# V stored at once, w2 behind the keys, four quads ahead, queries in units of two tiles

### What does this kernel compute?

```python
x = x + einsum('bct,bcd->bdt', x, w0[subjects])            # layer 0
q, k, v = x @ Wq.T, x @ Wk.T, x @ Wv.T                     # layer 1: 8 query heads, 4 key heads of 32
q, k = rope(rms(q, q_scale), pos), rope(rms(k, k_scale), pos)
k_blocks[blk, :, off], v_blocks[blk, :, off] = k, v        # the paged cache takes the new tokens
allowed = (kpos <= pos) & (kpos > pos - 128)               # over 257 blocks of 16 positions
p = softmax(where(allowed, q @ k_all.T * SCALE, -inf))
x = x + (p @ v_all) @ Wo.T
x = x + einsum('bct,bcd->bdt', x, w2[conditions])          # layer 2
x = x + x @ W.T + (x @ A[idx].T) @ Bm[idx].T * scaling[idx]  # layer 3
```

### What does the change do?

- SyncE stores values and keys to `kv_tok` ahead of w2's way through HBM, which now comes last.
- GpSimd gathers the quads of four tiles ahead of the overlays instead of two, and w2 after the first two; four quads, not six, are left between the overlays. It also makes the queries' cosine and sine tables and the masks of the first two tiles.
- Queries are squared, rotated and normalised in four units of two tiles instead of two of four. The first unit is done ahead of the loop, the others in turns 0, 1 to 2, and 3 to 4; each is transposed in turns 1, 3 and 5, and ScalarE moves all of them out of PSUM, VectorE none.
- All eight `x0_rows` run ahead of `x0_mixed`, over four PSUM banks; w2bd is copied behind them.

```diff
+NQ = 4
+QT_AT = (1, 3, 5)
...
+        def unit_tiles(n):
+            return half_of(n) if n < 2 else slice(2 * (n - 2), 2 * (n - 2) + 2)
...
-            sp.wait_ge(S["w2i"], 1)
-            for h in range(HPG):
-                sp.dma_start(w2_b[h].rearrange("c m d -> m c d"),
-                             w2r[16 * h:16 * h + 16, :].rearrange("m (c d) -> m c d", c=T)).then_inc(S["w2s"], 16)
             sp.wait_ge(S["bndg"], 16)
             sp.dma_start(kv_tok[B * T:B * T + P, :], bnd[:, :]).then_inc(S["kvs"], 16)
-            sp.wait_ge(S["w2s"], 16 * HPG)
-            for b in range(BPT):
-                sp.dma_start(w2d[32 * b:32 * b + 32, :, :], w2_b[b // HPG]).then_inc(S["w2dl"], 16)
+            tok_rows = kv_tok[0:B * T, :].rearrange("(i p) c -> p i c", p=P)
             sp.wait_ge(S["msd"], 3)
-            tok_rows = kv_tok[0:B * T, :].rearrange("(i p) c -> p i c", p=P)
             for half in range(2):
                 sp.wait_ge(S["ve"], HT * (half + 1))
                 sp.dma_start(tok_rows[:, half_of(half), VAT:ROW], kvn[:, half_of(half), VAT:ROW]).then_inc(S["kvs"], 16)
             for half in range(2):
                 sp.wait_ge(S["rot"], half + 1)
                 sp.dma_start(tok_rows[:, half_of(half), 0:VAT], kvn[:, half_of(half), 0:VAT]).then_inc(S["kvs"], 16)
+            sp.wait_ge(S["w2i"], 1)
+            for h in range(HPG):
+                sp.dma_start(w2_b[h].rearrange("c m d -> m c d"),
+                             w2r[16 * h:16 * h + 16, :].rearrange("m (c d) -> m c d", c=T)).then_inc(S["w2s"], 16)
+            sp.wait_ge(S["w2s"], 16 * HPG)
+            for b in range(BPT):
+                sp.dma_start(w2d[32 * b:32 * b + 32, :, :], w2_b[b // HPG]).then_inc(S["w2dl"], 16)
...
-            gather(w2r[:, :], w2, I("condb")[0:B], S["w2g"])
             pool.wait_ge(S["bi"], 1)
             gather(bnd[:, :], kv, bidx[:, 0:1], S["bndg"])
             pool.wait_ge(S["qi"], 1)
-            load_quads(0)
+            for i in range(2):
+                load_quads(i)
+            gather(w2r[:, :], w2, I("condb")[0:B], S["w2g"])
+            for i in range(2, HT):
+                load_quads(i)
+            pool.wait_ge(S["cc"], 2)
+            for dst, src in ((CC, cosT), (SS, sinT)):
+                nc.gpsimd.tensor_tensor(dst[:, :, 0:2, :], src[:, :, :].unsqueeze(2).broadcast_to([P, NT, 2, 16]),
+                                        sc1[:, 0:2, :].unsqueeze(1).broadcast_to([P, NT, 2, 16]), ALU.mult)\
+                    .then_inc(S["ccq"], 1)
             pool.wait_ge(S["w2g"], 16)
             nc.gpsimd.tensor_scalar(over(w2r[:, :], 0, (T + 1, T)), over(w2r[:, :], 0, (T + 1, T)), 1.0, None, ALU.add)\
                 .then_inc(S["w2i"], 1)
-            load_quads(1)
+            pool.wait_ge(S["lo"], 2)
+            for i in range(2):
+                nc.gpsimd.tensor_scalar(mask[:, i, 0:NJ * T], C("r"), lo[:, 1, i:i + 1], BIG, ALU.is_lt, ALU.mult)\
+                    .then_inc(S["mp"], 1)
+            nc.gpsimd.tensor_copy(mask[:, 0:2, NJ * T:], C("ownm").unsqueeze(1).broadcast_to([P, 2, T]))\
+                .then_inc(S["mp"], 1)
+            pool.wait_ge(S["mp"], 3)
+            nc.gpsimd.tensor_scalar(mask[:, 0:2, NJ * T - 1], fa[:, 0:2], 0.0, BIG, ALU.is_equal, ALU.mult)\
+                .then_inc(S["mp"], 1)
+            pool.wait_ge(S["mp"], 4)
+            for j in range(2):
+                nc.gpsimd.tensor_tensor(mask[:, 0:2, T * j], mask[:, 0:2, T * j], keep[:, j, 0:2], ALU.mult)\
+                    .then_inc(S["mask"], 1)
             pool.wait_ge(S["oi"], 1)
             pool.wait_ge(S["kvs"], 80)
             for i in range(NT):
                 overlay(i)
-                if i < NT - 2:
-                    load_quads(i + 2)
+                if i < HT:
+                    load_quads(i + HT)
...
-                acopy(x0k[:, i, :], ps[6 + i % 2][:, 0:256]).then_inc(S["xke"], 1)
+                acopy(x0k[:, i, :], ps[X0_BANKS[i % 4]][:, 0:256]).then_inc(S["xke"], 1)
+
+            def qT_out(c, bank):
+                act.wait_ge(S["qtp"], c + 1)
+                acopy(qT[:, 2 * c:2 * c + 2, :, :].rearrange("p i h t -> p (i h t)"), ps[bank][:, 0:512])\
+                    .then_inc(S["qte"], 1)
 
             for i in range(NT):
                 q_out(i)
-                if i == HT - 1:
-                    squares(2)
-                if i >= HT:
-                    w2bd_out(i - HT)
-            squares(3)
+                if i in (1, 3, 5):
+                    squares(2 + i // 2)
             x0_out(0)
+            root(2)
+            x0_out(1)
+            squares(5)
+            for i in range(2, NT):
+                x0_out(i)
+            for b in range(BPT):
+                w2bd_out(b)
+            x2a_out(0)
+            qT_out(0, Y_BANK)
             for i in range(1, NX):
-                x0_out(i)
-                x2a_out(i - 1)
-                if i == 2:
-                    root(2)
-                    root(3)
-            x2a_out(NX - 1)
+                x2a_out(i)
+            root(5)
             nc.scalar.activation(warm[:, 1:2], C("halfpi"), ACT.Exp)
-            for c in range(2):
-                act.wait_ge(S["qtp"], 2 * c + 2)
-                acopy(qT[:, 2 * c:2 * c + 2, :, :].rearrange("p i h t -> p (i h t)"), ps[4 + c][:, 0:512])\
-                    .then_inc(S["qte"], 2)
...
             kt_out(0)
-            for i in range(NX, NX + 2):
-                x0_out(i)
             for n in range(NT + 2):
                 m = n - 2
                 for h in range(H):
                         exponential(n, h)
                     if h == 0 and m >= 0:
                         om_evacuated(m)
-                    if n == 0 and h in (1, 3):
-                        x0_out(NX + 2 + h // 2)
-                    if n == 0 and h in (2, 4, 6, 7):
-                        x2a_out(NX + h // 2 - 1 if h < 7 else NT - 1)
+                    if h == 1 and n in QT_AT:
+                        qT_out(QT_AT.index(n) + 1, X_BANK)
+                    if n == 0 and h in (1, 3, 5, 7):
+                        x2a_out(NX + h // 2)
...
+            link(v.tensor_scalar(lo[:, 0, :], I("kvt"), -1.0, float(WINDOW - 1), ALU.mult, ALU.add))
+            v.tensor_scalar(keep[:, 0, :], d4, 2.5, None, ALU.is_lt)
+            v.tensor_scalar(keep[:, 1, :], d4, 1.5, None, ALU.is_lt).then_inc(S["lo"], 1)
+            v.scalar_tensor_tensor(out=lo[:, 1, :], in0=lo[:, 0, :], scalar=C("t"), in1=d4, op0=ALU.max,
+                                   op1=ALU.add).then_inc(S["lo"], 1)
...
-            tables(0)
             rope(1, (1, 2))
-            rope(1, (3, 0, 4))
+            rope(1, (3, 0))
+            inverse_roots(0, 2, 1.0)
             rope(0, (5,))
             rope(1, (5,))
...
+            dve.wait_ge(S["ccq"], 2)
             rope(2, (1, 2, 3, 0))
-            rope(3, (0,))
-            rope(2, (4, 5))
+            inverse_roots(2, 3, -SCALE)
+            rope(2, (5,))
+            for n in range(3, 2 + NQ):
+                rope(n, (0,))
...
-            link(v.tensor_scalar(lo[:, 0, :], I("kvt"), -1.0, float(WINDOW - 1), ALU.mult, ALU.add))
-            v.scalar_tensor_tensor(out=lo[:, 1, :], in0=lo[:, 0, :], scalar=C("t"), in1=d4, op0=ALU.max,
-                                   op1=ALU.add)
-            v.tensor_scalar(keep[:, 0, :], d4, 2.5, None, ALU.is_lt)
-            link(v.tensor_scalar(keep[:, 1, :], d4, 1.5, None, ALU.is_lt))
-
-            masks(slice(0, 2))
+            inverse_roots(3, 2 + NQ, -SCALE)
...
-                if n == 1:
-                    rope(3, (3,))
-                if n == 2:
-                    for c in range(2):
-                        dve.wait_ge(S["qtp"], HT + 2 * c + 2)
-                        v.tensor_copy(qT[:, HT + 2 * c:HT + 2 * c + 2, :, :].rearrange("p i h t -> p (i h t)"),
-                                      ps[X_BANK - c][:, 0:512]).then_inc(S["qte"], 2)
                 if n < NT:
                     transposes(n, 0)
                 if m >= 0:
                 if n < NT:
                     transposes(n, 1)
                 if n == 0:
-                    rope(3, (2,))
+                    rope(3, (2, 3, 5))
+                    dve.wait_ge(S["lo"], 2)
                     masks(slice(2, NT))
...
-                    rope(3, (4, 5))
+                if 1 <= n < 5:
+                    rope(4 + (n - 1) // 2, (1, 2) if n % 2 else (3, 5))
...
-                if i >= 2:
-                    pe.wait_ge(S["xke"], i - 1)
                 if i == 0:
                     pe.wait_ge(S["x0s"], NT)
                     pe.wait_ge(S["lw"], 2)
                 if i == 1:
                     pe.wait_ge(S["lke"], 1)
+                if i in (2, 3):
+                    pe.wait_ge(S["qe"], NT - 3 + i)
+                if i >= 4:
+                    pe.wait_ge(S["xke"], i - 3)
                 for c in range(2):
-                    last = tr(ps[6 + i % 2][:, c * P:(c + 1) * P], x0T[:, i, c, :], ident)
```

(120 more changed lines are left out.)

### Where does the old version spend its time?

The page is one execution under the profiler, slowest core; times in us unless marked ns, Lnnn a source line. Parts: engine busy times, 40 slices in busy tenths (PEclk is TensorE's granted clock), DMA queues, the critical chain, the costliest instruction groups (busy, mean ns, idle before and its releaser), DMA issues.

```text
span 194.2 us, 5683 instructions
## 1 busy us (share of the span) xinstructions
PE 123.7 (64%) x2462; PEld 102.8 (53%) x2462; DVE 85.7 (44%) x321; ACT 61.3 (32%) x160; POOL 60.9 (31%) x65
## 2 busy tenths in 40 slices
PE   7674099996560000021011688979999999999894
PEld 7564089884450000010000276958887888879763
DVE  3860637899930000000000267996565555756021
ACT  2240026559631000020000144936164372624110
POOL 4777400005777777777775000000000000000000
PEclk9958558999955555555555555558999999999999
DMA  5762831150144142351411000000000010000001
GB/s 181 245 209 66 212 122 27 58 165 4 35 129 101 60 143 50 106 145 42 123 36 39 0 0 3 5 3 3 29 5 30 3 34 13 23 30 3 30 13 44
DMA packets 10200, 12.47 MB, mean 64 GB/s; under 512 B 3400, under 2 KB 7890, under 8 KB 10176
## 3 DMA queue, kind: packets, MB, share of 16 engines
q0 software_dynamic: 3456, 6.74, 12.6%
q1 hardware_dynamic: 6432, 4.82, 8.0%
q10 hardware_dynamic: 288, 0.56, 0.8%
HBM read 13.38 MB, written 2.38 MB: 81 GB/s over the span
## 4 chain that ended last, share of the span: by engine, by line
PE 49%; issue 30%; ACT 9%; another core or an unknown queue 7%; DVE 3%; ACTq 0%
PE pp L883 10%; PE pp L865 8%; PE pp L749 7%; PE pp L911 5%; PE pp L929 3%; PE pp L898 3%; PE pp L921 3%; PE pp L822 2%; ACT pr L400 2%; PE pp L834 2%; PE pp L935 2%; PE pp L743 1%; PE pp L852 1%; ACT w2dd L296 1%
## 5 line engine op out<-in xcount | busy, mean ns | idle before, releaser
L258 POOL DMA_INDIRECT kvw<-kv_tok,oidx x40 | 40.3, 1006 | 35.6 <-DVE oidx L620 23.7
L865 PE MATMUL pp<-KT,qT 32*32 32x160 f32 x512 | 18.2, 361 | 49.6 <-issue 47.5
L651 DVE CUSTOM_DVE_ANT_0 sm<-pp,mask 128x160 f32<-128x160 f32 x64 | 16.4, 320 | 64.3 <-remote 55.4
L865 PEld LDWEIGHTS pp<-KT,qT 32*32 32x32 f32 x512 | 10.3, 118 | 56.3 <-issue 53.2
L400 ACT ACTIVATE pr<-sm,mn 128x160 f32<-128x160 f32 x64 | 22.4, 418 | 34.2 <-DVE mn L651 34.2
L883 PE MATMUL pp<-kvw,PT 32*64 32x33 f32 x1280 | 24.5, 228 | 0.8 <-issue 0.7
L883 PEld LDWEIGHTS pp<-kvw,PT 32*64 32x64 f32 x1280 | 22.4, 144 | 3.5 <-issue 1.9
L749 PE MATMUL pp<-wqkv_sb,x0T 128*128 128x128 f32 (+1 forms) x96 | 18.8, 344 | 7.6 <-ACT x0T L296 7.3
L749 PEld LDWEIGHTS pp<-wqkv_sb,x0T 128*128 128x128 f32 x96 | 15.9, 216 | 9.6 <-ACT x0T L296 7.7
L661 DVE STREAM_TRANSPOSE PT<-pr 128x640 f32<-128x640 f32 x16 | 13.3, 838 | 5.0 <-ACT pr L400 5.0
L296 ACT ACTIVATE KT<-pp 128x640 f32<-128x640 f32 x8 | 5.5, 694 | 25.9 <-issue 24.7
(11 more groups left out here) (159 smaller groups left out, 184.5 us busy)
## 6 DMA issues: line engine op xcount, KB each, us to landing
xs<-x SPq DMA_DIRECT2D x2, 512.0 KB
out<-sq SPq DMA_DIRECT2D x8, 128.0 KB, 1.7
kvw<-kv_tok,oidx POOLq DMA_INDIRECT x40
kv_tok<-kvn SPq DMA_DIRECT2D x2, 264.0 KB, 3.3
wqkv_sb<-wqkv ACTq DMA_DIRECT2D x1, 512.0 KB, 4.0
kv_tok<-kvn SPq DMA_DIRECT2D x2, 256.0 KB, 3.7
w_sb<-w SPq DMA_DIRECT2D x1, 384.0 KB
cst<-consts SPq DMA_DIRECT2D x1, 286.5 KB
```

The lines of the kernel that those rows point to most:

```text
L258: pool.indirect_dma_start(out=dst, out_offset=None, in_=src, in_offset=bass.IndirectOffsetOnAxis(ap=idx, axis=0), **kw).then_inc(s, 16)
L651: v.tensor_tensor_reduce(out=sm[:, h, :], in0=ps[h // HPG][:, WQ * (h % HPG):WQ * (h % HPG) + WQ], in1=mask[:, n, :], scale=1.0, scalar=FA ...
L865: last = mm(ps[g][cols, WQ * a:WQ * a + WQ], qT[rows, n, a, cols], KT[rows, n % 2, b, :], start=True, stop=True, tile_position=(32 * g, 32 ...
```

### How long did it take before?

| | before |
| --- | --- |
| median of three runs | 196.11 us |
| profiled execution, its time | 196.12 us |
| its span | 194.2 us |
| mean granted clock of TensorE | 0.753 |
| TensorE matmul busy | 123.7 us, 64% |
| VectorE busy | 85.7 us, 44% |
| ScalarE busy | 61.3 us, 32% |
| GpSimd busy | 60.9 us, 31% |

### Did it help?

| | before | after |
| --- | --- | --- |
| median, 10 runs each | 195.98 us (194.54 to 199.91) | 198.25 us (197.07 to 199.59) |
| profiled execution, its time | 196.12 us | 199.01 us |
| its span | 194.2 us | 197.0 us |
| mean granted clock of TensorE | 0.753 | 0.740 |

What follows compares the result with a forecast made beforehand. The prediction took the end of GpSimd's stream of gathers, which it read as holding up the other engines mid-span, to set the time: 196.1 - 2.5 - 0.9 + 1.0 - 1.2 = 192.5 us, range 184 to 199.5.

Steps and rivals of the forecast that it cites:

- 1.2 us of gain on the later turns: Later turns of the tile loop: less VectorE work and less data behind the stream of gathers save 1.2 us.
- Two gathers fewer in the stream: GpSimd's stream: two of 46 gathers go ahead of it, so its end comes 2.5 us earlier.
- the hole: Middle of the span, from 59.80 us: other engines nearly idle, read as held up by GpSimd's gathers until the stream ends.
- through the DMA engines: Mid-span: GpSimd's stream of gathers was read as holding up the other engines by way of the DMA engines; no separate size.
- That the start of the stream hardly moves: GpSimd's first gather, at 45.43 us, hangs on VectorE's list of rows, which the change was said to hardly move.
- The first minimum to the mixing of tile 0: First turn of the loop: 0.9 us saved on x0 rows against 1.0 us more for rotating queries.
- 1.0 us for VectorE's four half-size rotation steps: First turn: query rotation grows from one operation of 1.12 us to four, estimated 2.1 us, so 1.0 us more.
- 0.9 us for the x0 rows that leave it: First turn: the last x0 rows, 0.44 us of TensorE, and about as much for their copies leave, saving 0.9 us.
- The slower case named: w2 comes late among the gathers; mixing and first query unit caught mid-span, 7 us more, some 199.5 us.

### Why was the prediction wrong?

The forecast was 192.5 us (184 to 199.5) with faster as the likeliest case. The median of 198.25 us lies inside the range, but the change made the kernel slower: by 1.5% in the executions compared (1.0154), by 1.2% in the medians.

**The main cause: the loss is TensorE's clock.** In the changed kernel's trace it rises from 0.50 to 1.00 at 141.3 us, before the change at 132.5 us. The values and projections of the turn of tile 2 run at 1.2 instead of 2.4 GHz: the same work takes 12.38 instead of 7.31 us, on a path of TensorE work without idle time. With 1.05 us that the moved query transposes gave back there, the turn lost 4.0 us. Filling two idle stretches of TensorE ahead of it (2.2 and 0.56 us) with six unused multiplications took the changed kernel from 1.0154 to 0.9867 of before. The prediction had no term for the clock: it put 1.2 us of gain on the later turns, from the work that leaves VectorE and from less data behind the stream of gathers. That is the step that failed. In its place stood +4.0 us in the turn of tile 2, and from there to the end +0.34 us.

**How the change brought it about: in part open.** It took the eight transposes of the second query half out of the turn of tile 2, where they had kept TensorE at work for 1.7 us while ScalarE copied tile 0's mixed output, and left 0.56 us idle there. It also let TensorE reach the scores of tile 2 earlier than ScalarE, which first copies w2 for 2.6 us, so that a gap of 1.35 us grew to 2.2 us. One traced execution of each kernel shows:

| kernel | TensorE idle before the scores of tile 2 | idle behind the mixing of tile 0 | the clock rises, from the start of that mixing |
| --- | --- | --- | --- |
| before | 1.35 us | none, transposes | 2.8 us after |
| before, three unused multiplications in its gap | none | none, transposes | 2.5 us after |
| before, four quads ahead | 1.98 us | none, transposes | 15.3 us after |
| changed | 2.23 us | 0.56 us | 13.1 us after |
| changed, two quads ahead | 2.70 us | 0.56 us | 14.0 us after |
| changed, a pause in the stream of gathers | 0.99 us | 0.56 us | 12.7 us after |
| changed, larger gap filled | 0.24 us | 0.56 us | 13.9 us after |
| changed, smaller gap filled | 1.97 us | none, multiplications | 14.9 us after |
| changed, both filled | none | 0.34 us | 0.8 us ahead |

The rise comes at one of two places, some 10 to 16 us apart, and the three early ones have the larger gap at 1.35 us or closed. But no rule follows. With both gaps filled the clock rose before TensorE had reached the second filling, and with the larger alone filled the same work up to there did not raise it. By times and mean clocks, filling the larger alone made one of six executions early (median 197.83 us), the smaller alone gave a spread of 191.7 to 198.9 us (median 195.02), both gave 191.21 us with three of four early. The fillings are also full-size multiplications: they put work of another size in place of idle time, and no run separates the two. The change makes the late rise the rule, it didn't invent it: three of ten executions of the kernel before took 199.4 to 199.9 us, and with nothing but earlier quads it took 193.4 us in one execution and 197.2 to 200.3 us in three.

**Two gathers fewer in the stream: right, 2.5 us forecast, 2.6 measured.** From the first gather to VectorE's first minimum it takes 65.0 to 65.2 us in three kernels with 46 gathers and 62.2 to 62.6 us in five with 44. That the stream makes the hole is shown as well: a pause in it of 6.8 us brought the first minimum from 109.9 to 65.2 us. That it does so through the DMA engines, as the prediction had it, no run shows.

**That the start of the stream hardly moves: 1.9 us later in the profile (45.43 to 47.32), but not shown to be the change's doing.** TensorE stalls once in the first stage too, and restarted at 26.16 instead of 24.30 us in the two traces compared. Four more kernels with the same early code as the changed one restarted at 19.8 to 24.1 us and began their stream at 43.9 to 45.6 us, so that executions of one early code begin it up to 3.4 us apart (43.89 to 47.32). The kernel before with four quads ahead restarted at 26.50 us and began at 47.09; one trace doesn't settle whether the quads did it. The hole in all ended only 0.67 us earlier.

**The first minimum to the mixing of tile 0: forecast 0.1 us longer, measured 0.9 shorter.** The prediction added 1.0 us for VectorE's four half-size rotation steps in the first turn and took off 0.9 us for the x0 rows that leave it. The rotation was right: 2.1 us (115.44 to 117.53) instead of 1.2 (118.34 to 119.56). The stretch ahead of it shrank by more than forecast, from 7.76 to 5.53 us, and part of the gain went again to ScalarE's new copy of the queries, which the prediction put at nothing (0.5 us at 120.37 us). The changed kernel had the high clock from 114.0 to 117.6 us, the kernel before had 0.50 there: the scores of tile 1 took 1.31 instead of 2.14 us. So not all of this is the removed work.

**The slower case named was another one.** It had w2, arriving among the gathers, push the mixing of x and the first query unit into the hole. In the trace four mixings and the query transposes were done by 58.4 us and the keys of tile 0 by 59.0 us, ahead of the hole. What made it slower was not something that waits there, but work that ran at half speed.

Whether the change by itself is worth having isn't settled. With the gaps filled it is 1.3% ahead of before (0.9867, interval 0.979 to 0.9944, from three executions), while filling the gap of the kernel before gave it nothing (1.0019). But these two are not at the same clock: behind the first minimum the clock rose after 17.1 us in the first and after 21.5 us in the second.

### What carries over to other kernels?

When a change takes TensorE work out of a stretch where its clock is about to rise, price what follows at both clock levels, not at the durations of before. Look for it in the row of the granted clock and by comparing the same operation's mean before and after. Small idle stretches on TensorE behind a long stall can cost far more than their length (here 2.8 us of them, filled, made the kernel 2.8% faster, an estimated 5.6 us of 198.25), and unused multiplications in them are a cheap test of that. Where the clock can rise at two places, one trace of each kernel doesn't tell how often it takes which: compare the times of many executions too.

### What was not expected of the hardware?

- The clock did not simply follow the busy share in the trace. With the transposes' gap alone filled, TensorE had no idle stretch from 122.4 us on and the clock still rose near 139 us. In the kernel before it rose at 132.5 us, 4.8 us after its last gap, and right behind twelve full-size (128x128) records; with four quads ahead in that kernel the same twelve records (128.47 to 131.39 us) passed and it rose at 143.8 us. The Trainium skill, "TensorE: Matmul & The Clock Gate", Part 1, says that the same kernel can pass into the high clock at different points from run to run. The repeats agree: one kernel's executions were 191.69 to 198.85 us, at mean clocks from 0.745 to 0.786. The same section puts the cost of the ramp under 1% of a typical kernel's span; here the later rise alone cost 5.1 of 197.0 us, 2.6%, and the measurement decides.
- A stream of gathers on GpSimd that runs without pause kept TensorE, ScalarE and VectorE from issuing work whose inputs were ready: 64 small matmuls took 2.14 us while it stood still, and 109.68 + 0.95 - 76.78 = 33.9 us while it ran.
